# One sum for the best key pairs, query rows turned a slot later in two chunks, low queries first on VectorE

## The chip, the cores and the metric

The kernel runs on one core of one Trainium2 chip. Its engines are TensorE (PE, with its weight loads as PEld), VectorE (DVE), ScalarE (ACT), GpSimd (POOL) and SyncE (SP, which issues the DMAs). They run side by side and meet only at semaphores. The metric is device time in microseconds of one execution; each time below is of a whole execution of the kernel.

## The reference

Two transformer layers on x of [16, 128, 256]. The first has cross-attention and a mixture of experts, the second a recurrent mean with a layer norm, and then what this case is about: a product-key lookup beside a gated MLP. After the attention all tokens (16 batches of 128, 2048 in all) go through:

```python
# layer 0, experts (per token)
h = relu(flat @ shared_w1 + b1);  out = flat + h @ shared_w2 + b2
scores = sigmoid(flat @ centroids.T) + bias;  top 4 of 16 -> gating, normalised
rout += (relu(flat @ w1[e] + b1[e]) @ w2[e] + b2[e]) * gating[:, e]      # 16 experts
# layer 1, lookup and MLP
queries = (hidden @ W_q).reshape(2, n, 64)
routing = einsum('tnd,tdk->tnk', queries, keys)                 # 2 halves, 64 keys each
sx, sy = top 8 of each half
all_scores = (sx[:, :, None] + sy[:, None, :]).reshape(n, 64)   # the pairs
scores, pk = top_k(all_scores, 8)
ew = silu(x . down_embed[idx]) * softmax(scores)
out = mlp(x) + sum_k ew[k] * up_embed[idx[k]]
```

The pairs are 8 by 8 sums for each token.

## The kernel before

**Tiles and stages.** A first part, `front_phase` (lines 95 to 835), does the attention and takes some 275 us. The rest is `mlp_phase`. It splits the 2048 tokens into four chunks of 512 columns (four tiles of 128), numbered 0 to 3. For each chunk it goes through 25 hidden tiles (`UNITS`: 3 of the shared experts, 22 of the routed ones). I call one pass of that loop a slot: slot i of chunk j. In a slot TensorE does `up` of the tile four slots ahead (`AHEAD`; six matmuls of 512 columns), the side work, and `down` of the present tile (twelve of 256 columns). After the four chunks come 32 inner steps of the gated MLP (`gate_inner`, `up_inner`, `down_inner`), with the lookup's table in between.

**Every order is written out by hand.** Each engine has its own loop over the slots, with a function `side(j, i)` that names what is done beside the tiles in slot i, and every engine runs its list strictly in order. Semaphores do the rest. Values are kept as two 16-bit halves, high and low; ScalarE writes the high half, and VectorE (or GpSimd, for hidden tiles) the difference.

**The query rows.** In chunk j the finished rows of chunk j - 1 are mixed (three stages of VectorE, slots 1 to 16), GpSimd makes the reciprocal root in slot 17 (`mix_pow`), VectorE the shift in slot 18 (`query_shift`), ScalarE normalises the first tile in slot 18 (`normalise`, L1367), TensorE turns it in slot 19 (`turn`, L1141), ScalarE takes the high half in the same slot (`high`, L1378), and VectorE the low half one slot later (`low`, L1559). The other three tiles follow, a slot each. Turns use two banks by turns, and one waits for the low half of the one before the last. Also in these slots: VectorE's gate rows for the next chunk (L1599, slot 19) and their turn by TensorE (L1162, slot 21), ScalarE's copies of them (slot 21), and at the end of the chunk VectorE's `add_out` (L1618), four sums that empty the accumulators ps_o for TensorE's first `down` of the next chunk.

**The queries.** Two chunks later (chunk 2 for the tokens of chunk 0, chunk 3 for those of chunk 1) TensorE multiplies the turned rows by the query weights (L1212, slots 1 and 3) and by the keys (L1221, slot 5), all into one bank, ps_side. So the second query waits for VectorE's low half of the first (`query_low`, L1663, slot 2), and the keys for that of the second (slot 4).

**The pairs.** `best_pairs(h)` (the sums are L1693) runs in inner step 2 for the first eight batches and in step 18 for the rest, right after `best_of` (eight maxima of the keys). Behind it stand eight maxima of the pairs (L1697), a small subtraction (`lowered`, L1699), ScalarE's exponentials (`exponents`, L1456 and L1460, with a table load ahead), the sums and products of `pick_pairs` (L1717, L1718), `pick`, and `weigh` (L1734), whose weights TensorE turns (L1279). GpSimd's `lower_keys` (L1905) starts from the same maxima as the pairs.

Of the kernel before, what the change touches and what calls it, by code (L numbers as in the profile page):

```python
# [12 lines left out]
ALU = mybir.AluOpType  # L13
# [3 lines left out]
P = 128  # L17
# [931 lines left out]
def mlp_phase(nc, dram, t, w, x_t, scratch, routing, best):  # L949
# [25 lines left out]
    with ExitStack() as ctx:  # L975
# [116 lines left out]
        def turn_of_query(b):  # L1092

            j = b // TILES + 1
            return (2 * TILES * j + TILES if j < CHUNKS - 1 else TILES * (CHUNKS - 1 + j)) + b % TILES

        def rows_of(i):

            return P if i >= len(SHARED_M) else SHARED_M[i]
# [31 lines left out]
        def _(pe):  # L1131
# [159 lines left out]
            def side(j, i):  # L1291
                c = j - 2
                if c >= 0:
                    if i == 1:
                        query(c, 0)
                    if i == 3:
                        query(c, 1)
                    if i == 5:
                        keys(c)
                if j < CHUNKS - 1:  # L1300
                    if 1 <= i <= TILES:
                        turn(turn_of_route(TILES * (j + 1) + i - 1))
                    if i == 6:
                        router(j + 1)
                    if i == 21:
                        gates_turn(j + 1)
                if j > 0 and 19 <= i < 19 + TILES:
                    turn(turn_of_query(TILES * (j - 1) + i - 19))
                if j == CHUNKS - 1 and i == UNITS - 1:
                    query(CHUNKS - 2, 0)  # L1310

# [44 lines left out]
        def _(act):  # L1356
# [105 lines left out]
            def side(j, i):  # L1462
                c = j - 2
                if c >= 0:
                    if i == 1:
                        query_high(c, 0)
                    if i == 3:
                        query_high(c, 1)
                    if i == 5:
                        routes(c)  # L1470
                if j < CHUNKS - 1:
                    if 1 <= i <= TILES:
                        b = TILES * (j + 1) + i - 1
                        high(turn_of_route(b), b)
                    if i < TILES:
                        b = TILES * (j + 1) + i
                        normalise(turn_of_route(b), b)
                    if TILES < i <= 2 * TILES:
                        grow(TILES * (j + 1) + i - TILES - 1)
                    if i == 6:  # L1480
                        sigmoid(j + 1)
                    if i == 21:
                        gates_out(j + 1)
                        gates_high(j + 1)
                if j > 0:
                    if 19 <= i < 19 + TILES:
                        b = TILES * (j - 1) + i - 19
                        high(turn_of_query(b), b)
                    if 18 <= i < 18 + TILES:
                        b = TILES * (j - 1) + i - 18  # L1490
                        normalise(turn_of_query(b), b)
                if i in CUT_SLOTS:
                    k = CUT_SLOTS.index(i)
                    act.wait_ge(s["mlp_in"], 64 * (j + 1))
                    src, dst = mlp_quarter(j)[1][k]
                    act.activation(dst[0], src, ACT.Copy, scale=UP).then_inc(s["mlp_high"], 1)
                if j == CHUNKS - 1 and i == UNITS - 1:
                    query_high(CHUNKS - 2, 0)
# [57 lines left out]
        def _(dve):  # L1556
# [131 lines left out]
            def best_pairs(h):  # L1688

                rows, others = slice(h * HALF, (h + 1) * HALF), slice(NB + h * HALF, NB + (h + 1) * HALF)  # L1690
                dve.wait_ge(s["best"], SETS * (3 + h))
                for i in range(8):
                    dve.tensor_tensor(pairs[:, rows, i, :], best[:, others, :], best[:, rows, i:i + 1].broadcast_to([P, HALF, 8]),  # L1693
                                      ALU.add).then_inc(s["pairs"], 1)
                dve.wait_ge(s["pairs"], 8 * (h + 1))
                for b in range(h * HALF, (h + 1) * HALF):
                    dve.max(top[:, b, :], pairs[:, b]).then_inc(s["top"], 1)  # L1697
                dve.wait_ge(s["top"], (h + 1) * HALF)
                dve.tensor_tensor(lowered[:, rows], top[:, rows], top[:, rows, 0:1].broadcast_to([P, HALF, 8]), ALU.subtract).then_inc(s["lowered"], 1)  # L1699
# [50 lines left out]
                                             op0=ALU.mult, op1=ALU.add).then_inc(s["finished"], 1)  # L1750

            def side(j, i):
                if j > 0:
                    c = j - 1
                    if 1 <= i <= TILES:
# [14 lines left out]
                    if i == 22:  # L1770
                        gates_low(j + 1)
                c = j - 2
                if c >= 0:
                    if i == 2:
                        query_low(c, 0)
                    if i == 4:
                        query_low(c, 1)
                    if i == 12:
                        best_of(c)
                if j > 0 and 20 <= i < 20 + TILES:  # L1780
                    b = TILES * (j - 1) + i - 20
                    low(turn_of_query(b), b)
                if i - 1 in CUT_SLOTS:
                    k = CUT_SLOTS.index(i - 1)
# [219 lines left out]
```

## Time and profile before

| | us |
|---|---|
| median of 3 runs | 773.96 (772.69 to 775.58) |
| the profiled execution | 767.59 |
| its span | 765.8 |
| TensorE busy | 677.9 |
| VectorE busy | 557.3 |
| ScalarE busy | 446.9 |
| GpSimd busy | 282.5 |

A profile is one execution. Its span runs from the first to the last instruction, and 1.8 us lie around it. Starts in the rows below count from the span's start. A timeline row gives the start, the time to the end of the last of its instructions, how many there were, and in brackets the idle time of the engine before it with the operation that ended it. The ends of matmuls are modelled, and two groups in a row overlap in them by 0.17 us.

### The profile page before, as it was taken

The page shows a single profiled execution, that of the slowest core. Times are in us where ns is not written, and L with a number is a line of the kernel's source. Part 1 is how long each engine was busy: PE and PEld are TensorE (multiplying, and loading weights), DVE is VectorE, ACT ScalarE, POOL GpSimd, SP SyncE. Part 2 cuts the span into 40 slices and gives each one's busy share as a digit, 9 for nine tenths or more (in the row PEclk, how much of TensorE's full clock was granted, in tenths as well). Part 3 has the DMA queues.
Part 4 walks back from the last instruction along what each step waited for, and adds up shares of the span by engine and source line. Part 5 has one row for each costly group of instructions (what it writes and reads, how often), then busy time and mean ns, then how long its engine had stood idle before and what let it go on. Part 6 is the DMA issues. An engine that isn't in the chain of part 4 may idle for free.

```text
span 765.8 us, 14814 instructions
## 1 busy us (share of the span) xinstructions
PE 677.9 (89%) x5653; PEld 406.4 (53%) x5653; DVE 557.3 (73%) x1184; ACT 446.9 (58%) x810; POOL 282.5 (37%) x234
## 2 busy tenths in 40 slices
PE   3768777777878959999999999999999899999998
PEld 2543323332333326666766666666665565665665
DVE  5669989999789746554699369836964986749654
ACT  2126899989777957755855675566563424334232
POOL 4000145354230025644585348534742433122111
PEclk9957999999899979999999999999999999999999
DMA  4721343433321040001001000100000000000000
GB/s 146 227 65 55 98 135 108 119 110 100 107 67 32 11 157 16 2 1 49 1 1 42 8 1 1 45 5 1 2 2 1 0 1 29 1 29 1 28 1 28
DMA packets 38926, 35.12 MB, mean 46 GB/s; under 512 B 6180, under 2 KB 34376, under 8 KB 38728
## 3 DMA queue, kind: packets, MB, share of 16 engines
q1 hardware_dynamic: 38856, 34.17, 14.8%
q8 instruction: 45, 0.74, 0.4%
q14 instruction: 25, 0.20, 0.1%
HBM read 25.49 MB, written 8.68 MB: 45 GB/s over the span
## 4 chain that ended last, share of the span: by engine, by line
PE 53%; DVE 7%; issue 2%; ACT 2%; POOL 0%; DVEq 0%; ACTq 0%; POOLq 0%
PE ps_h L1178 15%; PE ps_o L1197 15%; PE ps_h L1229 6%; PE ps_o L1258 4%; PE ps_o L1287 3%; PE ps_turn L1229 2%; PE ps_turn L1272 2%; PE ps_side L1212 1%; PE ps_turn L1279 1%; PE ps_turn L1141 1%; DVE w L1693 1%; DVE act_h L1611 1%; PE ps_o L1193 1%; ACT act_h L1407 1%; DVE mix_stats L1623 1%
## 5 line engine op out<-in xcount | busy, mean ns | idle before, releaser
L685 DVE TENSOR_REDUCE neg_max<-scores 128x2 f32<-128x512 f32 x256 | 161.7, 681 | 24.5 <-PE scores L352 23.9
L1882 POOL TENSOR_TENSOR hidden<-act_h,hidden 128x512 f16<-128x512 f32 (+1 forms) x100 | 120.0, 1200 | 125.8 <-ACT hidden L1418 125.5
L562 ACT ACTIVATE probs<-scores_t 128x512 f32<-128x512 f32 x256 | 139.3, 602 | 36.0 <-PE scores_t L368 33.4
L1197 PE MATMUL ps_o<-w,hidden 128*128 128x256 f16 x1056 | 131.6, 273 | 0.0
L1178 PE MATMUL ps_h<-x_t,w 128*128 128x512 f16 x528 | 128.3, 379 | 0.0
L1611 DVE TENSOR_TENSOR act_h<-act_h,gates 128x512 f32<-128x512 f32 x88 | 71.5, 813 | 71.8 <-ACT act_h L1407 68.9
L1197 PEld LDWEIGHTS ps_o<-w,hidden 128*128 128x128 f16 x1056 | 103.2, 98 | 24.8
L1407 ACT ACTIVATE act_h<-ps_h,b 128x512 f32<-128x512 f32 x88 | 60.8, 690 | 86.1 <-PE ps_h L1178 85.3
L400 PE MATMUL sums<-probs,v_wide 128*32 128x256 f32 x1024 | 82.8, 410 | 9.5 <-ACT probs L562 9.3
L352 PE MATMUL scores<-stack 25*128 25x256 f16 x512 | 55.4, 296 | 33.2 <-DVE neg_max L685 27.0
L1888 POOL TENSOR_TENSOR hidden<-act_h,hidden 128x512 f16<-128x512 f32 x32 | 39.4, 1232 | 119.4 <-ACT hidden L1439 119.4
L1178 PEld LDWEIGHTS ps_h<-x_t,w 128*128 128x128 f16 x528 | 51.6, 98 | 43.7
L1418 ACT ACTIVATE hidden<-act_h 128x512 f16<-128x512 f32 (+1 forms) x100 | 62.1, 621 | 4.5 <-DVE act_h L1611 3.7
L822 POOL TENSOR_TENSOR stage<-stage,scale_of 128x1408 f32<-128x1408 f32 (+5 forms) x14 | 28.7, 2062 | 92.1 <-DMA stage<-in_L_ffn_routed_w_dram 75.2
L352 PEld LDWEIGHTS scores<-stack 25*128 25x128 f16 x512 | 15.6, 95 | 80.3 <-DVE neg_max L685 71.2
L368 PE MATMUL scores_t<-stack 27*128 27x256 f16 x512 | 52.5, 284 | 0.5 <-ACT probs L562 0.2
L1258 PE MATMUL ps_o<-down,hidden 128*128 128x256 f16 x384 | 47.0, 273 | 0.0
L1229 PE MATMUL ps_h<-x_t,gate 128*128 128x512 f16 x192 | 46.7, 379 | 0.0
L400 PEld LDWEIGHTS sums<-probs,v_wide 128*32 128x32 f32 x1024 | 22.7, 112 | 39.2 <-ACT probs L562 21.8
L1258 PEld LDWEIGHTS ps_o<-down,hidden 128*128 128x128 f16 x384 | 37.5, 98 | 9.4
L1439 ACT ACTIVATE hidden<-act_h 128x512 f16<-128x512 f32 x32 | 20.0, 624 | 33.4 <-DVE act_h L1685 33.4
L1433 ACT ACTIVATE w<-ps_h 128x512 f32<-128x512 f32 x32 | 18.9, 591 | 25.6 <-PE ps_h L1229 25.6
(211 smaller groups left out, 1097.4 us busy)
## 6 DMA issues: line engine op xcount, KB each, us to landing
parts_room<-part SPq DMA_DIRECT2D x48, 128.0 KB, 2.0
stack<-parts_room SPq DMA_DIRECT2D x64, 96.0 KB
stage<-in_L_ffn_routed_w_dram SPq DMA_DIRECT2D x8, 704.0 KB, 4.7
x<-in_x_dram SPq DMA_DIRECT2D x4, 512.0 KB, 7.8
context<-in_ctx_dram SPq DMA_DIRECT2D x4, 512.0 KB, 6.7
summary<-summary_room SPq DMA_DIRECT2D x1, 2048.0 KB, 7.6
out_dram<-x SPq DMA_DIRECT2D x8, 256.0 KB, 2.2
stage<-in_L_ffn_gate_w_dram SPq DMA_DIRECT2D x4, 256.0 KB, 3.2
```

Of the source, the lines that this page charges most:

```text
L352: mm = pe.matmul(scores[:, score_bank(n, u), tt * D:(tt + 1) * D], stack[rows_of, n % RING, 0, g, tt * P:(tt + 1) * P], stack[rows_of, n % ...
L400: mm = pe.matmul(sums[32 * r:32 * r + 32, gh, :], v_wide[:, n % 2, st, at:at + 32], probs[:, (4 * n + g) % 3, r, st, :], start=(gp == 0 an ...
L562: act.activation(probs[:, (4 * n + g) % 3, r], scores_t[:, (16 * n + u) % 3, :].rearrange("p (s t) -> p s t", s=ST), ACT.Exp, scale=HD ** ...
L685: dve.tensor_reduce(neg_max[:, n % 2, at:at + ST], scores[:, score_bank(n, u), :].rearrange("p (s t) -> p s t", s=ST), AX.X, ALU.max, nega ...
L1178: mm = pe.matmul(ps_h[0:rows, n % BANKS, :], lhs, x_t[:, b, c, j * CHUNK:(j + 1) * CHUNK], start=(k == 0 and c == 0), stop=(k == 2 and c = ...
L1197: mm = pe.matmul(ps_o[:, q // 2, q % 2, :], hidden[0:rows, n % BUFS, a, q * P:(q + 1) * P], rhs, start=(i == 0 and k == 0 and q % 2 == 0), ...
L1229: mm = pe.matmul(ps_gu[f % 2][which], w[name][:, a, c, i * P:(i + 1) * P], x_t[:, b, c, j * CHUNK:(j + 1) * CHUNK], start=(k == 0 and c == ...
L1258: mm = pe.matmul(ps_o[:, q // 2, q % 2, :], hidden[:, (FIRST + f) % BUFS, a, q * P:(q + 1) * P], w["down"][:, b, i * D:(i + 1) * D], start ...
L1407: act.activation(act_h[0:rows, n % BUFS], ps_h[0:rows, n % BANKS], ACT.Relu, bias=bias_of, scale=DOWN).then_inc(s["relu"], 1)
L1418: act.activation(hidden[0:rows, n % BUFS, 0], act_h[0:rows, n % BUFS], ACT.Copy).then_inc(s["h_high"], 1)
L1611: dve.tensor_tensor(act_h[:, n % BUFS], act_h[:, n % BUFS], gates[:, j % 2], ALU.mult).then_inc(s["gated"], 1)
L1882: pool.tensor_tensor(hidden[0:rows, n % BUFS, 1], act_h[0:rows, n % BUFS], hidden[0:rows, n % BUFS, 0], ALU.subtract).then_inc(s["h_low"], 1)
```

## The change

Three edits, all in `mlp_phase`.

1. In `best_pairs` eight sums of [128, 8, 8], one for each of the first half's best keys, become one of [128, 8, 8, 8], with both inputs stretched over the missing axis. The semaphore counts one in place of eight.
2. `query_turns(j)` gives the slot of the first query turn: 20 in chunks 1 and 2, still 19 in chunk 3. TensorE's `turn`, ScalarE's `high` and `normalise` and VectorE's `low` move with it, each a slot later. `query_shift` and the gate rows stay where they were.
3. In slots 2 and 4 of chunks 2 and 3 `query_low` stands first in VectorE's side work rather than behind the mix statistics and the low half of a turned tile.

```diff
+        def query_turns(j):
+            return 20 if j < CHUNKS - 1 else 19
...
-                if j > 0 and 19 <= i < 19 + TILES:
-                    turn(turn_of_query(TILES * (j - 1) + i - 19))
+                if j > 0 and 0 <= i - query_turns(j) < TILES:
+                    turn(turn_of_query(TILES * (j - 1) + i - query_turns(j)))
...
-                    if 19 <= i < 19 + TILES:
-                        b = TILES * (j - 1) + i - 19
+                    if 0 <= i - query_turns(j) < TILES:
+                        b = TILES * (j - 1) + i - query_turns(j)
                         high(turn_of_query(b), b)
-                    if 18 <= i < 18 + TILES:
-                        b = TILES * (j - 1) + i - 18
+                    if 0 <= i + 1 - query_turns(j) < TILES:
+                        b = TILES * (j - 1) + i + 1 - query_turns(j)
                         normalise(turn_of_query(b), b)
...
-                for i in range(8):
-                    dve.tensor_tensor(pairs[:, rows, i, :], best[:, others, :], best[:, rows, i:i + 1].broadcast_to([P, HALF, 8]),
-                                      ALU.add).then_inc(s["pairs"], 1)
-                dve.wait_ge(s["pairs"], 8 * (h + 1))
+                dve.tensor_tensor(pairs[:, rows], best[:, others, :].unsqueeze(2).broadcast_to([P, HALF, 8, 8]),
+                                  best[:, rows, :].unsqueeze(3).broadcast_to([P, HALF, 8, 8]), ALU.add).then_inc(s["pairs"], 1)
+                dve.wait_ge(s["pairs"], h + 1)
...
             def side(j, i):
+                if j > 1 and i in (2, 4):
+                    query_low(j - 2, i // 2 - 1)
                 if j > 0:
...
-                if c >= 0:
-                    if i == 2:
-                        query_low(c, 0)
-                    if i == 4:
-                        query_low(c, 1)
-                    if i == 12:
-                        best_of(c)
-                if j > 0 and 20 <= i < 20 + TILES:
-                    b = TILES * (j - 1) + i - 20
+                if c >= 0 and i == 12:
+                    best_of(c)
+                if j > 0 and 0 <= i - 1 - query_turns(j) < TILES:
+                    b = TILES * (j - 1) + i - 1 - query_turns(j)
                     low(turn_of_query(b), b)
```

How the instructions stand in a row, before and now. Lines of the new kernel are 3 or 4 higher from line 1097 to 1755.

TensorE in chunk 2, from the `up` of slot 19 on (L1178 is up, L1197 down, L1141 the turn of rows, L1162 that of the gate rows). Before:

```order
L1178 MATMUL ps_h<-x_t,w 128x512 x6
L1141 MATMUL ps_turn<-ident,normed 128x128 x2
L1197 MATMUL ps_o<-w,hidden 128x256 x12
L1178 MATMUL ps_h<-x_t,w 128x512 x6
L1141 MATMUL ps_turn<-ident,normed 128x128 x2
L1197 MATMUL ps_o<-w,hidden 128x256 x12
L1178 MATMUL ps_h<-x_t,ws 128x512 x6
L1162 MATMUL ps_side<-ident,gate_rows 128x128 x4
L1141 MATMUL ps_turn<-ident,normed 128x128 x2
L1197 MATMUL ps_o<-w,hidden 128x256 x12
L1178 MATMUL ps_h<-x_t,ws 128x512 x6
```

Now (L1182, L1201, L1145, L1166):

```order
L1182 MATMUL ps_h<-x_t,w 128x512 x6
L1201 MATMUL ps_o<-w,hidden 128x256 x12
L1182 MATMUL ps_h<-x_t,w 128x512 x6
L1145 MATMUL ps_turn<-ident,normed 128x128 x2
L1201 MATMUL ps_o<-w,hidden 128x256 x12
L1182 MATMUL ps_h<-x_t,ws 128x512 x6
L1166 MATMUL ps_side<-ident,gate_rows 128x128 x4
L1145 MATMUL ps_turn<-ident,normed 128x128 x2
L1201 MATMUL ps_o<-w,hidden 128x256 x12
L1182 MATMUL ps_h<-x_t,ws 128x512 x6
L1145 MATMUL ps_turn<-ident,normed 128x128 x2
```

The first turn of rows stands behind another down and up, and the one beside the gate rows is the second, not the third.

ScalarE in the same place, from the relu of slot 18 on (L1407 relu, L1418 the high half of a hidden tile, L1367 the normalise, L1378 the high half of turned rows). Before:

```order
L1407 ACTIVATE act_h<-ps_h,b 128x512
L1418 ACTIVATE hidden<-act_h 128x512
L1367 ACTIVATE normed<-x,shift,rstd 128x256
L1407 ACTIVATE act_h<-ps_h,b 128x512
L1418 ACTIVATE hidden<-act_h 128x512
L1378 ACTIVATE x_t<-ps_turn 128x2x128
L1367 ACTIVATE normed<-x,shift,rstd 128x256
L1407 ACTIVATE act_h<-ps_h,b 128x512
```

Now (L1411, L1422, L1371, L1382):

```order
L1411 ACTIVATE act_h<-ps_h,b 128x512
L1422 ACTIVATE hidden<-act_h 128x512
L1411 ACTIVATE act_h<-ps_h,b 128x512
L1422 ACTIVATE hidden<-act_h 128x512
L1371 ACTIVATE normed<-x,shift,rstd 128x256
L1411 ACTIVATE act_h<-ps_h,b 128x512
L1422 ACTIVATE hidden<-act_h 128x512
L1382 ACTIVATE x_t<-ps_turn 128x2x128
L1371 ACTIVATE normed<-x,shift,rstd 128x256
```

The first normalise has one more pair of hidden-tile operations ahead of it.

VectorE in slot 2 of chunk 2, from the gate product on (L1611; L1663 is the low half of the query, L1623 and L1625 the statistics). Before:

```order
L1611 TENSOR_TENSOR act_h<-act_h,gates 128x512
L1623 BN_STATS mix_stats<-x 128x6
L1625 BN_AGGR mix_moments<-mix_stats 128x2
L1559 TENSOR_TENSOR x_t<-ps_turn,x_t 128x2x128
L1663 SCALAR_TENSOR_TENSOR q_line<-ps_side,q_line 64x512
L1611 TENSOR_TENSOR act_h<-act_h,gates 128x512
```

Now (L1615, L1667, L1627, L1629):

```order
L1615 TENSOR_TENSOR act_h<-act_h,gates 128x512
L1667 SCALAR_TENSOR_TENSOR q_line<-ps_side,q_line 64x512
L1627 BN_STATS mix_stats<-x 128x6
L1629 BN_AGGR mix_moments<-mix_stats 128x2
L1563 TENSOR_TENSOR x_t<-ps_turn,x_t 128x2x128
L1615 TENSOR_TENSOR act_h<-act_h,gates 128x512
```

The query's low half comes right behind the gate product, and the statistics and the rows' low half behind it; slot 4 likewise.

VectorE in inner step 2, at the pairs (w is the room in the old expert weights that pairs, top and lowered lie in). Before:

```order
L1669 MAX best_keys<-routing 128x8 x8
L1693 TENSOR_TENSOR w<-best_keys 128x8x8 x8
L1697 MAX w<-w 128x8 x8
L1699 TENSOR_TENSOR w<-w 128x64
L1685 SCALAR_TENSOR_TENSOR act_h<-ps_h,w 128x512
```

Now:

```order
L1673 MAX best_keys<-routing 128x8 x8
L1696 TENSOR_TENSOR w<-best_keys 128x512
L1700 MAX w<-w 128x8 x8
L1702 TENSOR_TENSOR w<-w 128x64
L1689 SCALAR_TENSOR_TENSOR act_h<-ps_h,w 128x512
```

One row of 512 elements stands where eight of 64 stood.

## Rows read from the trace of the kernel before

**Rows 1.** the page, part 1: busy us (share of span) xinstructions
```profile
PE 677.9 (89%) x5653; PEld 406.4 (53%) x5653; DVE 557.3 (73%) x1184; ACT 446.9 (58%) x810; POOL 282.5 (37%) x234
```

**Rows 2.** TensorE's waits, 270 to 766 us: total us, times, longest us
```profile
PE ps_turn L1141 <- ACT normed L1367: 9.0, 5, 4.8
PE ps_turn L1279 <- DVE w L1734: 4.3, 4, 2.2
PE ps_side L1221 <- DVE q_line L1663: 1.5, 2, 0.8
PE ps_side L1212 <- DVE q_line L1663: 0.7, 2, 0.4
```

**Rows 3.** timeline of TensorE: start, us, operation [idle before <-releaser]
```profile
415.78 0.47 PE L1141 MATMUL ps_turn<-ident,normed 128*128 128x128 f32 x2 [1.06 <-ACT normed L1367]
...
431.81 1.46 PE L1178 MATMUL ps_h<-x_t,w 128*128 128x512 f16 x6
433.11 1.47 PE L1197 MATMUL ps_o<-ws,hidden 128*128 128x256 f16 x12
...
448.88 1.46 PE L1178 MATMUL ps_h<-x_t,w 128*128 128x512 f16 x6
451.17 0.64 PE L1221 MATMUL ps_side<-keys,q_line 128*128 128x64 f16 x16 [0.82 <-DVE q_line L1663]
...
488.73 1.46 PE L1178 MATMUL ps_h<-x_t,w 128*128 128x512 f16 x6
492.05 0.48 PE L1141 MATMUL ps_turn<-ident,normed 128*128 128x128 f32 x2 [1.86 <-ACT normed L1367]
```

**Rows 4.** timeline of VectorE, chunk 2, slots 18 and 19
```profile
490.16 1.11 DVE L1673 SCALAR_TENSOR_TENSOR shift<-moments,rstd 128x4 f32<-128x4 f32 x1
...
491.80 0.23 DVE L1586 TENSOR_TENSOR kept<-score,member 128x64 f32<-128x64 f32 x1
...
493.52 1.77 DVE L1599 TENSOR_SCALAR gate_rows<-kept,inverse 128x128 f32<-128x128 f32 x4
```

**Rows 5.** the page, part 5: one ScalarE operation, mean ns of one
```profile
L1418 ACT ACTIVATE hidden<-act_h 128x512 f16<-128x512 f32 (+1 forms) x100 | 62.1, 621 | 4.5 <-DVE act_h L1611 3.7
```

**Rows 6.** timeline of VectorE, start of chunk 2
```profile
432.03 1.41 DVE L1618 SCALAR_TENSOR_TENSOR x<-ps_o,x 128x256 f32<-128x256 f32 x4
...
440.76 0.69 DVE L1611 TENSOR_TENSOR act_h<-act_h,gates 128x512 f32<-128x512 f32 x1 [1.18 <-ACT act_h L1407]
...
442.34 0.73 DVE L1663 SCALAR_TENSOR_TENSOR q_line<-ps_side,q_line 64x512 f16<-64x512 f32 x1
...
448.27 0.69 DVE L1611 TENSOR_TENSOR act_h<-act_h,gates 128x512 f32<-128x512 f32 x1 [2.97 <-ACT act_h L1407]
```

**Rows 7.** timeline of VectorE, first call of the pairs
```profile
593.20 3.36 DVE L1693 TENSOR_TENSOR w<-best_keys 128x64 f32<-128x64 f32 x8
...
599.32 0.69 DVE L1717 TENSOR_TENSOR w<-routing 128x512 f32<-128x512 f32 x1 [0.40 <-ACT w L1460]
```

**Rows 8.** instructions of L1693: ns min/median/max, first and last start, forms
```profile
L1693 DVE TENSOR_TENSOR w<-best_keys x16: 210/213/1190, 593.2 to 690.5; 128x64 f32<-128x64 f32 x16
```

**Rows 9.** timeline of GpSimd beside the two calls
```profile
593.72 2.07 POOL L1905 TENSOR_TENSOR w<-routing,best_keys 128x512 f32<-128x512 f32 x2
...
688.85 1.15 POOL L1888 TENSOR_TENSOR hidden<-act_h,hidden 128x512 f16<-128x512 f32 x1
```

**Rows 10.** timeline of ScalarE beside the two calls
```profile
594.64 1.28 ACT L1456 ACT_TABLE_LOAD   x1
597.99 0.26 ACT L1456 ACTIVATE w<-w 128x64 f32<-128x64 f32 x1 [2.07 <-DVE w L1699]
...
692.20 0.26 ACT L1456 ACTIVATE w<-w 128x64 f32<-128x64 f32 x1 [2.37 <-DVE w L1699]
```

**Rows 11.** timeline of TensorE, the weights' turn after each call
```profile
605.29 0.66 PE L1279 MATMUL ps_turn<-ident,w 128*128 128x128 f32 x4 [2.21 <-DVE w L1734]
...
698.22 0.66 PE L1279 MATMUL ps_turn<-ident,w 128*128 128x128 f32 x4 [1.56 <-DVE w L1734]
```

## What the change does to the time, predicted

> **What bounds the kernel now.** The page's busy line comes first: TensorE is busy 89% of the 765.8 us span, VectorE 73% [rows 1]. So time can only go where TensorE stands still, and the next view is the list of whom it waits for after the attention part, from 270 us on [rows 2]. Four entries there belong to this change: 9.0 us on the normalised rows that it turns (five waits), 4.3 us on the table weights that VectorE makes (four waits), and 1.5 and 0.7 us on the low halves of the queries (two waits each).
>
> The timeline of TensorE shows where they lie. Its bracket counts idle from a modelled end: six up matmuls that start at 448.88 leave TensorE free 1.30 us later (431.81 to 433.11 is one such step), at 450.18, and the keys start at 451.17, a gap of 0.99 under a bracket of 0.82 [rows 3]. I add that 0.17 to each bracket, since the next start is what counts.
>
> **Turned rows one slot later.** A slot is one hidden tile: up, side work, down, about 2.6 us. In chunk 1 the first query turn stands with a bracket of 1.06, in chunk 2 with 1.86 [rows 3]; with 0.17 each that is 1.23 and 2.03. The releaser is ScalarE's normalise [rows 2], which needs VectorE's shift, and that ran from 490.16 to 491.27 in chunk 2 [rows 4]. Nothing about the shift moves, but the turn does: TensorE does down(19), up(24) and only then the turn. From 488.73 that is up to 490.0, down to 491.3, up to 492.6. ScalarE meanwhile does relu and the high half of the next tile first (the order rows show it), then the normalise: three operations of some 0.6 us each [rows 5] after up(23) at 490.2, with the shift ready at 491.27, so done by 492.05, 0.6 us ahead of TensorE. Both stalls go, 3.26 us.
>
> What is late next? First, the turn of the gate rows in slot 21. It used to follow the stall; now TensorE arrives in chunk 2 at 492.6 + 0.3 for the turn + 1.3 + 1.3 = 495.5. The gate rows began at 493.52 and took 1.77, to 495.29 [rows 4]. That would be just in time, but ScalarE no longer stalls, so it feeds GpSimd earlier: the subtraction of a hidden tile now starts near 491.5, over the product of two SBUF tiles at 491.80 [rows 4]. The trace shows such a VectorE product held to 1.19 us where 0.21 is usual while GpSimd ran [rows 8]. I put 0.8 us on the gate rows, so 0.6 us of wait in chunk 2, less 0.1 that the next turn gives back: -0.5. In chunk 1 the stall was 0.8 us shorter, TensorE arrives later against the same VectorE chain, and I take 0. Bounds: 0 to -1.0 for both.
>
> Second, VectorE's last low half is now in slot 24, straight ahead of the four sums that empty the accumulators. These took 1.41 us from 432.03, and TensorE needs two of them at 433.11 [rows 3, 6]: half of 1.41 later is 432.74. A low half in front, of the same 256 elements, costs a quarter of 1.41 or 0.35, and the last write some 0.1 more, so 433.2: 0.08 us late per chunk border, two borders, -0.16. If the high half from ScalarE came later still, up to -0.5. This part: 3.26 - 0.5 - 0.16 = **2.6 us** (1.8 to 3.3).
>
> **Low queries first.** In slots 2 and 4 of chunks 2 and 3 VectorE did statistics and a low half ahead of the query. In slot 2 of chunk 2 its gate product starts at 440.76 (after waiting for ScalarE, so VectorE is following, not leading), the query's low half of 0.74 only at 442.34 [rows 6]. Put first it starts at 441.4, 0.9 us earlier, and no wait of TensorE there is longer than 0.4 + 0.17 [rows 2]. In slot 4 the gate product is at 448.27, the low half would be at 448.9 to 449.6, TensorE free at 450.18 [rows 3, 6]. Chunk 3 has the same pattern. All four waits go: 1.5 + 0.7 + 4 x 0.17 = **2.9 us** (at least 2.3, if one keeps half a microsecond). The 0.7 us that the statistics and the low half of the rows lose is covered: the next turn uses the other bank, and VectorE waits for ScalarE ahead of both gate products, 1.18 and 2.97 us [rows 6]. If that cover were gone, it would cost 0.7 per slot, four times.
>
> **One stretched sum.** Eight sums of 64 elements took 3.36 us at 593.20, and the second call has the same eight; the single one has 512. Its nearest row is another sum of 512 with stretched rows, 0.69 us at 599.32 [rows 7]. But a group of eight alone would take some 1.4 us (the median is 0.21, and they overlap) [rows 8]; 2 us of the 3.4 are time in which GpSimd's two subtractions, 2.07 us from 593.72, alternate with them [rows 9]. So I count who holds what. First call: the new sum is released when GpSimd's tile ends near 593.7, ends at 594.3; GpSimd's pair then takes 594.3 to 596.35; the maxima and the small subtraction behind them took 1.43 (the sums ended at 596.56), so the eight maxima, which have one input, end at 595.5; the subtraction has two and must wait to 596.35. The exponential starts at 596.5 rather than 597.99 [rows 10]: 1.45 us. Second call: GpSimd's pair ended at 688.85, where its hidden tile began [rows 9]; the new sum stands between the two, from 687.8 to 688.4, and moves that tile to 689.45 to 690.6. The maxima end at 689.6, so the small subtraction waits for the tile, and the exponential starts at 690.75, also 1.45 us before 692.20 [rows 10]. All after the exponential moves along (key exponentials, pair sums, pick, weigh), and TensorE's gaps there are 2.21 + 0.17 and 1.56 + 0.17 [rows 11], so both gains reach it: **2.9 us**. Best case: the small subtraction slips in ahead of GpSimd, and the table load of ScalarE, 1.28 us from 594.64, ends last at 595.92 [rows 10]: 2.04, and no more than the whole gap of 1.73 in the second call; 3.5 with a little lost there. Worst case, a sum of twice 0.69: 1.4 in all.
>
> By the Trainium skill (VectorE: DVE Perf Modes, "The TRN2 errata") each VectorE instruction pays a fixed part, (N + 151) cycles at 0.96 GHz, so eight sums cost 1.79 us and one 0.69; an estimate by that alone is 1.1 us per call. The trace agrees on the single durations, but the call took three times as long. The GPSIMD Engine Reference ("Key points") says that GpSimd contends with VectorE instructions of two SBUF inputs, which fits the 1.19 us row. By the fixed part alone the whole sum would be 2.6 + 2.9 + 2.2 = 7.7 us.
>
> **Sum.** 2.6 + 2.9 + 2.9 = 8.4 us. The profiled execution took 767.59 (span 765.8 and 1.8 around it), so it would be 759.2; the median of the three runs is 773.96, 6.4 above that one execution, and I subtract the same from it: **765.6 us**. Ends of the terms: 1.8 + 2.3 + 1.4 = 5.5 and 3.3 + 2.9 + 3.5 = 9.7, so 764.3 to 768.5; the three runs spread by 2.9, so I widen by a good microsecond.
>
> **The rivals.**
> 1. The waits only change place in the turns: TensorE meets the gate rows or the next normalised rows, and nothing of 2.6 is left. For it: VectorE goes from the shift to the gate rows without a pause. Against: the shift is ready 1.3 us ahead of the new turn [rows 4]. 773.96 - 5.8 = 768.2. Chance 0.12.
> 2. GpSimd does not stand in the way and everything is at its best end: 773.96 - 9.7 = 764.3. Chance 0.14.
> 3. More is given back at the borders and in the gate rows than I count, and one query wait stays: 5 us, 769.0. Chance 0.08.
> 4. Slower: the stretched sum is slow, because both inputs repeat elements and one jumps back every eight. VectorE would hold TensorE at 605.29 and 698.22. It decides from 3.4 + 5.5 / 2 = 6.1 us per sum, where it eats the other two parts. At the pace of the slowest row, 1.19 per 64 elements, it takes 9.5 and costs 12.2 - 5.5 = 6.7 us: 780.7. Against: the sum at 599.32 also repeats elements and took 0.69 [rows 7]. Chance 0.03.
> 5. VectorE's new order does nothing measurable, since the median of before carries 6 us that no trace explains and can move by itself: within 0.5%. Chance 0.05.
>
> The forecast has the remaining 0.58. A measurement of this kernel tells about 0.5% (3.9 us) from no change, so faster means under 770.1. That holds for the forecast and rivals 1 and 2, and for most of 3: 0.87; same 0.10; slower 0.03. The range 762.8 to 769.5 takes in the forecast, rivals 1 and 2 and the end of the third, with the spread of the runs.
>
> **What would show each step.** Turns: the rows of TensorE on the normalised rows near 417 and 492 without a bracket, a bracket of 0.3 to 0.7 at the gate rows' turn in chunk 2 only, and the accumulators' sums after a low half with less than 0.2 us of gap. Queries: no bracket at the four places, the list of waits without q_line. Sum: one row of 0.6 to 1.3 us twice; exponentials 1.45 us earlier against the weights' turn; brackets of about 0.75 and 0.1 in place of 2.21 and 1.56. The prediction is wrong if the turn in slot 20 waits for ScalarE, if the new sum takes over 2 us, or if VectorE falls behind in slots 6 to 18 so that gaps come back there.

## The result, and the profile after

The changed kernel took 761.2 us in the median of four runs (760.08 to 764.5); the kernel before, beside it, 773.33 (770.57 to 775.58, four runs). The ratio is 0.9886, with a 95% interval of 0.985 to 0.9922: faster, by 1.1%. The forecast was 765.6 against 773.96, a ratio of 0.9892. The medians lie 12.1 us apart, more than the traces can explain: the first turn of rows, where the part that the change touches begins, stood anywhere from 279.4 to 286.2 us in the traces of this study, whatever the kernel. So the ratio and the distances inside a trace are what I argue from; the ratio on the 773.96 of the forecast is 765.1, inside my range, while 761.2 as it stands lies 1.6 below its lower end.

The profiled execution took 760.08 us with a span of 758.3, 7.5 less than before. Its first part was 1.37 us longer (first turn of rows at 280.88, before at 279.51), so what follows is 8.9 us shorter, where 8.4 was forecast. Busy time, the page's part 1:

```profile
PE 679.2 (90%) x5653; PEld 408.5 (54%) x5653; DVE 553.6 (73%) x1170; ACT 447.2 (59%) x810; POOL 284.1 (37%) x234
```

TensorE's work is the same as in [rows 1]; VectorE has the 14 instructions less that two calls of one sum save. TensorE's waits from 270 us on (total us, times, longest us):

```profile
PE ps_turn L1145 <- ACT normed L1371: 6.1, 3, 4.8
PE ps_turn L1283 <- DVE w L1737: 1.3, 4, 0.6
```

Beside [rows 2], the normalised rows fell from 9.0 to 6.1, the table weights from 4.3 to 1.3, and the entries for q_line are gone.

**Turned rows.** TensorE in chunk 2, from the down of slot 19 on, in the timeline:

```profile
488.71 1.47 PE L1201 MATMUL ps_o<-w,hidden 128*128 128x256 f16 x12
490.02 1.46 PE L1182 MATMUL ps_h<-x_t,w 128*128 128x512 f16 x6
491.31 0.39 PE L1145 MATMUL ps_turn<-ident,normed 128*128 128x128 f32 x2
...
494.14 0.60 PE L1166 MATMUL ps_side<-ident,gate_rows 128*128 128x128 f32 x4
```

No bracket stands at the turn, where [rows 3] had 1.86, nor at the gate rows' turn, where I had forecast 0.6. VectorE and GpSimd beside it tell why:

```profile
490.49 0.94 DVE L1590 TENSOR_TENSOR kept<-score,member 128x64 f32<-128x64 f32 x1
...
492.93 0.87 DVE L1603 TENSOR_SCALAR gate_rows<-kept,inverse 128x128 f32<-128x128 f32 x4
```

```profile
490.19 1.16 POOL L1882 TENSOR_TENSOR hidden<-act_h,hidden 128x512 f16<-128x512 f32 x1 [0.26 <-ACT hidden L1422]
493.81 1.61 POOL L1882 TENSOR_TENSOR hidden<-act_h,hidden 128x512 f16<-128x512 f32 x1 [2.46 <-ACT hidden L1422]
```

The product `kept` was held as forecast, 0.94 for the 0.23 of [rows 4]. But the gate rows, 1.77 before [rows 4], took 0.87: GpSimd's next tile began only as they ended. In the kernel before, one ran beside them:

```profile
493.08 1.54 POOL L1882 TENSOR_TENSOR hidden<-act_h,hidden 128x512 f16<-128x512 f32 x1 [1.82 <-ACT hidden L1418]
```

The chunk's border, VectorE and then TensorE:

```profile
432.12 0.41 DVE L1563 TENSOR_TENSOR x_t<-ps_turn,x_t 128x256 f16<-128x256 f32 x1
432.45 1.40 DVE L1622 SCALAR_TENSOR_TENSOR x<-ps_o,x 128x256 f32<-128x256 f32 x4
```

```profile
431.89 1.46 PE L1182 MATMUL ps_h<-x_t,w 128*128 128x512 f16 x6
433.34 1.36 PE L1201 MATMUL ps_o<-ws,hidden 128*128 128x256 f16 x11
```

The last row is cut short by the end of the view; the group has twelve matmuls. The four sums now have the low half ahead of them, and down starts 1.45 after up, where it took 1.30 [rows 3]: 0.15 lost, 0.08 forecast.

**Queries.** TensorE at both places of chunk 2, without a bracket (0.39 and 0.82 before):

```profile
442.90 1.46 PE L1216 MATMUL ps_side<-x_t,query 128*128 128x512 f16 x6
...
448.56 1.46 PE L1182 MATMUL ps_h<-x_t,w 128*128 128x512 f16 x6
449.86 0.63 PE L1225 MATMUL ps_side<-keys,q_line 128*128 128x64 f16 x16
```

**Pairs.** VectorE and GpSimd at the first call:

```profile
588.58 1.12 DVE L1696 TENSOR_TENSOR w<-best_keys 128x512 f32<-128x512 f32 x1
589.73 1.11 DVE L1700 MAX8 w<-w 128x8 f32<-128x64 f32 x8
590.88 0.84 DVE L1702 TENSOR_TENSOR w<-w 128x64 f32<-128x64 f32 x1
```

```profile
588.00 1.16 POOL L1888 TENSOR_TENSOR hidden<-act_h,hidden 128x512 f16<-128x512 f32 x1 [3.11 <-ACT hidden L1443]
589.11 2.53 POOL L1905 TENSOR_TENSOR w<-routing,best_keys 128x512 f32<-128x512 f32 x2
```

The sum takes 1.12 us for 3.36 [rows 7], the maxima take 1.11 beside GpSimd as they do elsewhere, and the small subtraction (L1702) ends at 591.72, just behind GpSimd's pair (591.64). The second call: sum 1.18, subtraction 0.93. TensorE's turns of weights:

```profile
599.04 0.66 PE L1283 MATMUL ps_turn<-ident,w 128*128 128x128 f32 x4 [0.57 <-DVE w L1737]
...
690.68 0.66 PE L1283 MATMUL ps_turn<-ident,w 128*128 128x128 f32 x4 [0.27 <-DVE w L1737]
```

2.21 and 1.56 [rows 11] became 0.57 and 0.27.

**A measure for the experiments.** The expectations below count from TensorE's first turn of rows to the end of the span. That count has a part in it that varies by itself: from the first turn of rows to the turn of the gate rows in chunk 0, where no edit changes anything, it is 12.61 and 13.03 us in two traces of the kernel before, and 12.5 to 13.4 in all. So I take instead the distance from TensorE's turn of the gate rows in chunk 0 to its last group of downs. Before:

```profile
292.12 0.60 PE L1162 MATMUL ps_side<-ident,gate_rows 128*128 128x128 f32 x4
...
759.49 2.78 PE L1258 MATMUL ps_o<-down,hidden 128*128 128x256 f16 x24
```

After:

```profile
293.50 0.60 PE L1166 MATMUL ps_side<-ident,gate_rows 128*128 128x128 f32 x4
...
751.95 2.78 PE L1262 MATMUL ps_o<-down,hidden 128*128 128x256 f16 x24
```

That is 467.37 and 458.45, 8.92 less. I call it the distance.

### The profile page after: what moved, and what is told of

Read it like the earlier page. It is cut to its first block, busy times and chain, and to the rows that moved or that the text cites. A ratio compares the mean times of both kernels' runs of the same rounds, so it can differ in the third digit from the quotient of the medians.

```text
span 758.3 us, 14800 instructions
## 1 busy us (share of the span) xinstructions
PE 679.2 (90%) x5653; PEld 408.5 (54%) x5653; DVE 553.6 (73%) x1170; ACT 447.2 (59%) x810; POOL 284.1 (37%) x234
## 4 chain that ended last, share of the span: by engine, by line
PE 57%; DVE 3%; ACT 1%; issue 1%; POOL 0%; DVEq 0%; ACTq 0%; POOLq 0%
PE ps_h L1182 17%; PE ps_o L1201 17%; PE ps_h L1233 6%; PE ps_o L1262 4%; PE ps_o L1291 3%; PE ps_turn L1233 2%; PE ps_turn L1276 2%; PE ps_side L1216 1%; PE ps_turn L1283 1%; PE ps_turn L1145 1%; PE ps_o L1197 1%; POOL rstd L1942 0%; DVE w L1721 0%; DVE w L1737 0%; PE ps_side L1158 0%
## 5 line engine op out<-in xcount | busy, mean ns | idle before, releaser
L1201 PE MATMUL ps_o<-w,hidden 128*128 128x256 f16 x1056 | 131.6, 273 | 0.0
L1182 PE MATMUL ps_h<-x_t,w 128*128 128x512 f16 x528 | 128.3, 379 | 0.0
L1615 DVE TENSOR_TENSOR act_h<-act_h,gates 128x512 f32<-128x512 f32 x88 | 71.5, 813 | 67.6 <-ACT act_h L1411 64.8
L1201 PEld LDWEIGHTS ps_o<-w,hidden 128*128 128x128 f16 x1056 | 103.2, 98 | 24.9
L1411 ACT ACTIVATE act_h<-ps_h,b 128x512 f32<-128x512 f32 x88 | 60.8, 691 | 85.7 <-PE ps_h L1182 85.0
L1182 PEld LDWEIGHTS ps_h<-x_t,w 128*128 128x128 f16 x528 | 51.6, 98 | 43.7
L1422 ACT ACTIVATE hidden<-act_h 128x512 f16<-128x512 f32 (+1 forms) x100 | 62.1, 621 | 5.6 <-DVE act_h L1615 3.9
L1449 ACT ACTIVATE w<-ps_turn 128x512 f32<-128x512 f32 x16 | 9.6, 597 | 43.0 <-PE ps_turn L1276 43.0
```

Source lines behind the costliest of these rows:

```text
L1182: mm = pe.matmul(ps_h[0:rows, n % BANKS, :], lhs, x_t[:, b, c, j * CHUNK:(j + 1) * CHUNK], start=(k == 0 and c == 0), stop=(k == 2 and c = ...
L1201: mm = pe.matmul(ps_o[:, q // 2, q % 2, :], hidden[0:rows, n % BUFS, a, q * P:(q + 1) * P], rhs, start=(i == 0 and k == 0 and q % 2 == 0), ...
L1411: act.activation(act_h[0:rows, n % BUFS], ps_h[0:rows, n % BANKS], ACT.Relu, bias=bias_of, scale=DOWN).then_inc(s["relu"], 1)
L1422: act.activation(hidden[0:rows, n % BUFS, 0], act_h[0:rows, n % BUFS], ACT.Copy).then_inc(s["h_high"], 1)
L1615: dve.tensor_tensor(act_h[:, n % BUFS], act_h[:, n % BUFS], gates[:, j % 2], ALU.mult).then_inc(s["gated"], 1)
```

## The experiments

The theory: three independent removals of waits, worth 2.6, 2.9 and 2.9 us, the eight pair sums being slow because GpSimd's subtractions, which read two tiles from SBUF as they do, hold each of them. The rivals: waits that only change place, and eight sums that are slow by their number alone.

| kernel | ratio to before (95%) | distance, us | less than before |
|---|---|---|---|
| the kernel before, again | 0.9998 (0.9974 to 1.0022) | 467.37 | 0.00 |
| pairs alone | 0.9963 (0.9934 to 0.9992) | 464.45 | 2.92 |
| eight sums, GpSimd behind them | 0.9954 (0.9927 to 0.998) | 465.12 | 2.25 |
| turns alone | 0.9953 (0.9927 to 0.9979) | 464.33 | 3.04 |
| low queries alone | 0.9976 (0.9951 to 1.0001) | 466.12 | 1.25 |
| low queries alone, again | 1.0001 (0.9982 to 1.002) | 466.14 | 1.23 |
| low queries and pairs | 0.9966 (0.9944 to 0.9988) | 463.23 | 4.14 |
| the whole change | 0.9886 (0.985 to 0.9922) | 458.45 | 8.92 |
| the whole change, again | 0.9891 (0.9859 to 0.9924) | 458.44 | 8.93 |
| after, GpSimd behind the sum | 0.9875 (0.9851 to 0.9899) | 458.63 | 8.74 |
| after, turns later in chunk 3 too | 0.9867 (0.9842 to 0.9893) | 457.55 | 9.82 |
| after, low half behind the border sums | 0.9881 (0.9847 to 0.9916) | 458.19 | 9.18 |
| after, both of these | 0.9885 (0.9854 to 0.9915) | 457.26 | 10.11 |

The distance repeats to 0.02 us in the three kernels that ran twice. In four traces (turns alone, low queries and pairs, turns later in chunk 3 too, low half behind the border sums) the turn at which it starts had waited 1.66 or 1.67 us, and the group behind it starts 0.47 later rather than 0.44, so their distances are 0.03 too long. The medians can't part kernels that are 1 us apart.

**Pairs alone** (edit 1 on the kernel before).

```diff
-                for i in range(8):
-                    dve.tensor_tensor(pairs[:, rows, i, :], ...).then_inc(s["pairs"], 1)
-                dve.wait_ge(s["pairs"], 8 * (h + 1))
+                dve.tensor_tensor(pairs[:, rows], ...).then_inc(s["pairs"], 1)
+                dve.wait_ge(s["pairs"], h + 1)
```

> Only the stretched sum, on the kernel before. Theory one (the parts are separate, each worth the TensorE gaps that it closes): the brackets at the two turns of weights fall from 2.21 and 1.56 to about 0.6 and 0.3, the other gaps of the kernel before stay, and the time from the first turn of rows to the end falls by 2.9 us (486.3 to 483.4), 0.4% of the whole. Theory two (the parts share a cause, VectorE being late, so that one alone gives more or less than its own gaps): the brackets at the queries or the turned rows change as well, or the sum of the three parts alone differs from 8.9 us by more than 1.

TensorE's brackets at the weights are 0.57 and 0.27, every other one is as before (0.39, 0.83, 0.31 and 0.73 at the queries and keys, 1.05 and 1.87 at the turned rows), and the distance falls by 2.92: the term of 2.9 stands.

**Eight sums, GpSimd behind them.** The kernel before with one wait changed: GpSimd starts `lower_keys` after the sums, not after the maxima.

```diff
-                    pool.wait_ge(s["best"], SETS * (3 + h))
+                    pool.wait_ge(s["pairs"], 8 * (h + 1))
```

> The kernel before, its eight sums kept, but GpSimd's two subtractions start only when the sums are done. If the eight sums pay for GpSimd (my count), the group takes 1.9 us in the first call (it still waits for GpSimd's hidden tile) and 1.4 in the second instead of 3.36 and 3.52, and the turns of weights come 0.5 to 1.5 us earlier, although not one instruction is saved. If they pay for their own fixed parts, the group stays at 3.4 us and the kernel does not get faster, or gets slower by the later subtractions, up to 2 us per call.

VectorE's eight sums in the two calls:

```profile
595.72 1.60 DVE L1693 TENSOR_TENSOR w<-best_keys 128x64 f32<-128x64 f32 x8
...
688.83 1.16 DVE L1693 TENSOR_TENSOR w<-best_keys 128x64 f32<-128x64 f32 x8
```

In the second call GpSimd did nothing beside them: 1.16 us. In the first its hidden tile ran from 595.13 to 596.28: 1.60. The brackets fell from 2.21 to 1.27 and from 1.56 to 0.25. So 2.25 us are gained with all eight instructions kept, by keeping GpSimd's pair away from them; merging them into one sum gains 2.92. The two are different ways to most of the same gain, and the number of instructions by itself is the smaller part of the matter: undisturbed, eight sums take 1.16 and one 0.68 (next experiment).

**After, GpSimd behind the sum.** The same wait in the changed kernel.

```diff
-                    pool.wait_ge(s["best"], SETS * (3 + h))
+                    pool.wait_ge(s["pairs"], h + 1)
```

> The changed kernel with GpSimd's two subtractions behind the stretched sum. By my count the sum itself takes 0.69 us in the second call instead of 1.18 (nothing of GpSimd's is beside it), and still about 1.1 in the first, where a hidden tile of GpSimd's is; the exponential starts up to 0.7 us earlier in the second call. The turn of weights there waits only 0.27 us, so TensorE gains at most 0.3 us, the whole within 0.5 us of the changed kernel. If the stretched sum is slow in itself, it stays at 1.1 to 1.2 us in both calls.

```profile
587.98 1.12 DVE L1696 TENSOR_TENSOR w<-best_keys 128x512 f32<-128x512 f32 x1
...
680.62 0.68 DVE L1696 TENSOR_TENSOR w<-best_keys 128x512 f32<-128x512 f32 x1
```

Undisturbed the sum takes 0.68 us, the time of its neighbour in [rows 7]; stretching both inputs costs nothing beside that one. The first call still has the hidden tile beside it. Yet the first bracket grew to 0.79: GpSimd's pair ends 0.22 later against TensorE, and the small subtraction ends with it. With one sum the wait on GpSimd no longer pays.

**Turns alone** (edit 2 on the kernel before).

```diff
+        def query_turns(j):
+            return 20 if j < CHUNKS - 1 else 19
...
-                if j > 0 and 19 <= i < 19 + TILES:
+                if j > 0 and 0 <= i - query_turns(j) < TILES:
...
```

> Only the turned rows one slot later. Theory one: brackets 1.06 and 1.86 gone, nothing at the gate rows, because VectorE makes them in 0.9 instead of 1.8 us once GpSimd's subtraction no longer runs beside them; 0.15 us lost at each of two chunk borders; the time from the first turn of rows to the end falls by 3.2 us (to 483.1). Theory two: the waits at the queries, which come after it in the next chunk, grow, and less than 2.5 us is left.

No bracket is left at a turn of rows in chunks 1 and 2, none at the gate rows there, and those at the queries and keys did not grow (0.40, 0.83, 0.31, 0.73), which theory two needed; the distance is 3.04 less, against 2.6 forecast. From the first turn of rows to the end it is only 2.3 less (484.0), as the stretch ahead of the distance was 0.7 longer in this trace. The trace shows there what the gate rows' hold can be. At the start of the expert part, where the edit changes nothing, VectorE and TensorE:

```profile
290.58 2.45 DVE L1603 TENSOR_SCALAR gate_rows<-kept,inverse 128x128 f32<-128x128 f32 x4
```

```profile
293.18 0.63 PE L1166 MATMUL ps_side<-ident,gate_rows 128*128 128x128 f32 x4 [1.67 <-DVE gate_rows L1603]
```

GpSimd's two hidden tiles ran from 290.31, for 2.44 us. In the first trace of the kernel before the same four took 0.87 and ended as GpSimd began. That wait of 1.66 or 1.67 stands in four of the fourteen traces and in none of the others.

**After, turns later in chunk 3 too.**

```diff
-            return 20 if j < CHUNKS - 1 else 19
+            return 20
```

> The changed kernel with the turned rows of chunk 3 a slot later too. Theory one: the bracket of 0.69 at the first turn there goes, but slots 21 to 23 have no up matmuls, so each turn comes 1.6 us after the last while ScalarE needs a relay of high half and normalise; brackets of 0.6 appear at two or three of them, and the last low half is ahead of the query that TensorE wants in slot 24. Between 0.3 us faster and 1.5 us slower than the changed kernel. A simple theory, that a slot later is a wait less everywhere, gives 0.9 to 1.5 us faster.

Of two brackets in chunk 3, 0.69 and 0.61, the first is gone and nothing new stands behind it: 0.90 us less than the changed kernel.

**After, low half behind the border sums.**

```diff
-                if j > 0 and 0 <= i - 1 - query_turns(j) < TILES:
+                if j > 0 and 0 <= i - 1 - query_turns(j) < (TILES if j == CHUNKS - 1 else TILES - 1):
...
                 if i == 0 and j > 0:
                     add_out(j - 1)
+                if i == 0 and j > 1:
+                    low(turn_of_query(TILES * (j - 1) - 1), TILES * (j - 1) - 1)
```

> The changed kernel with the last low half of chunks 1 and 2 behind the four sums that empty the accumulators, not ahead of them. The first down matmuls of chunks 2 and 3 start 1.30 us after the up before them instead of 1.45: 0.3 us faster in all, seen in the trace only. If the low half is not the cause of the 0.15 us, they stay.

```profile
437.86 1.46 PE L1182 MATMUL ps_h<-x_t,w 128*128 128x512 f16 x6
439.16 1.04 PE L1201 MATMUL ps_o<-ws,hidden 128*128 128x256 f16 x8
```

The last row is again cut by the end of the view. Down starts 1.30 after up again, and 0.26 us are gained at two borders: the loss there was the low half ahead of the sums.

**Low queries alone** (edit 3 on the kernel before).

```diff
             def side(j, i):
+                if j > 1 and i in (2, 4):
+                    query_low(j - 2, i // 2 - 1)
...
-                if c >= 0:
-                    if i == 2:
-                        query_low(c, 0)
-                    if i == 4:
-                        query_low(c, 1)
-                    if i == 12:
-                        best_of(c)
+                if c >= 0 and i == 12:
+                    best_of(c)
```

> Only the low queries first. Theory one: the four brackets at queries and keys (0.39, 0.82, 0.31, 0.72) are gone, those of the turned rows stay at 1.06, 1.86 and 0.7, and the time from the first turn of rows to the end falls by 2.9 us (to 483.4). Theory two: TensorE arrives earlier at the turned rows of chunk 2 while VectorE does not, so the bracket of 1.86 grows by up to the 1.5 us saved in that chunk, and only some 1.4 us are left.

All four waits are gone, those at the turned rows stay (1.06 and 1.85, so nothing changed place), and the trace gains 2.9 us up to 606 us. Then it loses 1.67. TensorE there:

```profile
606.24 0.66 PE L1279 MATMUL ps_turn<-ident,w 128*128 128x128 f32 x4 [2.21 <-DVE w L1734]
606.73 1.92 PE L1229 MATMUL ps_h<-x_t,up 128*128 128x512 f16 x6
608.44 2.73 PE L1258 MATMUL ps_o<-down,hidden 128*128 128x256 f16 x12
611.00 1.46 PE L1272 MATMUL ps_turn<-table_down,x_t 128*128 128x512 f16 x6
```

The twelve downs take 2.73 where 1.47 is usual. By stretches of 4 us (busy us of each engine, then the granted clock, DMA share and GB/s) the clock is below full:

```profile
604.00:608.00 4.00, 1.79 (x10) 1.02 (x10) 3.93 (x8) 1.71 (x3) 2.48 (x2) 0.95 0.00 0
608.00:612.00 4.00, 4.00 (x19) 2.46 (x18) 3.40 (x9) 0.00 (x0) 0.72 (x1) 0.63 0.00 0
```

From 608 to 610 us it is 0.50, the level of 1.2 GHz; up to 607, through the wait of 2.21 us and 0.8 us behind it, it is 1.00. In the kernel before the clock stays at 1.00 behind the same wait.

**Low queries alone, again.** No edit.

> The kernel with the low queries first alone, once more. Its first profiled execution had none of the four waits, yet lost 1.67 us behind the turn of the weights that waits 2.21 us for VectorE in the first table part: the granted clock of TensorE fell to half for some 3.4 us there, and did not in the kernel before, where the same wait is as long. Theory: that loss comes by chance, in some executions and not in others, and has nothing to do with the edit; then it is there or not in this profile, and the median is 2 to 3 us below the kernel before (ratio 0.996 to 0.9975). Rival: the edit brings it each time; then it is in this profile again and the ratio is 0.9978 or more.

The same loss, 1.68, at the same place. TensorE there, by 4 us:

```profile
600.00:604.00 4.00, 1.80 (x10) 0.95 (x10) 3.91 (x8) 1.71 (x3) 2.48 (x2) 0.91 0.00 0
604.00:608.00 4.00, 4.00 (x20) 2.40 (x19) 3.45 (x9) 0.00 (x0) 0.72 (x1) 0.66 0.00 0
```

The ratio of 1.0001 is even worse than 1.2 us would make it (0.9984), which its interval holds. Both signs that the expectation names for its rival are there; the theory of a loss by chance wanted a ratio of 0.9975 at most.

**Low queries and pairs** (edits 3 and 1, the two diffs above together).

> Low queries first and the stretched sum, turned rows as before. Theory: the two do not touch each other, and the stretched sum shortens the wait of 2.21 us to 0.57 us, behind which the clock fell; so no fall of the clock at the first table turn, no waits at queries and keys, brackets of 0.57 and 0.27 us, and 5.8 us less than before from the first turn of rows on (ratio 0.991 to 0.9935). Rival: the clock falls there all the same, and 4.2 us are left (ratio 0.9945).

Neither theory had it right. The fall at the weights is gone with the long wait, but the clock fell behind the other long one, at the turn of rows in chunk 2:

```profile
493.53 0.47 PE L1141 MATMUL ps_turn<-ident,normed 128*128 128x128 f32 x2 [1.86 <-ACT normed L1367]
493.84 2.41 PE L1197 MATMUL ps_o<-w,hidden 128*128 128x256 f16 x12
496.05 2.24 PE L1178 MATMUL ps_h<-x_t,w 128*128 128x512 f16 x6
```

```profile
492.00:496.00 4.00, 2.47 (x14) 1.95 (x15) 3.86 (x9) 2.45 (x5) 2.18 (x2) 0.78 0.03 3
496.00:500.00 4.00, 4.00 (x24) 2.49 (x22) 1.73 (x7) 1.68 (x4) 0.49 (x2) 0.80 0.68 226
```

The granted clock is 0.78 and 0.80 in these two stretches. By the starts that follow them the downs cost 0.90 and the ups 0.78 more, 1.68 in all once again: 5.82 forecast, 4.14 measured. That is the rival's 4.2, but with the fall at another place.

**The kernel before, again.** No edit.

> The kernel before once more, for a second trace of it. The kernel with low queries first alone lost 1.68 us of its gain in both of its traces, to a granted clock of one half behind the wait of 2.21 us at the first turn of weights. If that comes with the edit, this trace shows a clock of 1.00 behind its waits of 1.86 and 2.21 us, as the first did, and 486.3 us from the first turn of rows to the end. If it comes by chance in any kernel that has these long waits, it may be here too, as some 3.4 us at a clock of 0.50 behind one of the two, and 488.0 us. Ratio to itself 0.998 to 1.002.

A clock of 1.00 in every stretch behind its waits of 1.85 and 2.21, and the same distance to 0.01. So the three traces with the low queries moved and a wait of 1.85 us or more left show one fall each. Five traces with such a wait and the low queries where they were show none: the two of the kernel before, pairs alone (1.87), turns alone (2.20) and the eight sums with GpSimd behind them (1.86). Three of three against none of five speaks for a fall that comes with edit 3 and not by chance; how an edit at the queries brings it on 80 us later, or in the one kernel 40, no run here shows.

**The whole change, again.** No edit.

> The changed kernel once more, on the chip of the next one. The same waits as in its first profile: 0.69 and 0.61 us at turns of rows in chunk 3, 0.57 and 0.27 us at turns of weights; ratio 0.986 to 0.990.

The same waits, and 458.44.

**After, both of these** (the turns in all chunks and the low half behind the border sums).

> The changed kernel with chunk 3's query turns one slot later too, and the last low query of a chunk behind the output sums of the border. Theory: the two gains seen apart add up: 0.9 us in chunk 3 (the wait of 0.69 us gone) and 0.15 us at each of two borders, so 1.2 us less than the changed kernel from the first turn of rows to the end; that is 0.16 percent, so the two medians may not tell it, and the traces do. Rival: the border's low query now comes late for the chunk's keys or for the mixing of the finished tiles, and a wait of 0.1 to 0.5 us stands there.

The distance is 1.19 us less than that of the changed kernel, 0.90 and 0.26 added up, and no new wait stands anywhere, against the rival. It is the best version by the traces; the medians on the same chip, 760.71 and 761.39, agree in sign and prove nothing by themselves.

## Why the prediction held, and where it missed

**What bounds the kernel.** TensorE's gaps did. The gains of the three edits, 3.04 (turns alone), 2.91 (read at the four places in the changed kernel) and 2.92 (pairs alone), add up to the 8.9 measured, so beyond the 0.30 at the borders nothing that was freed came back elsewhere.

**Turned rows: the mechanism was right, one term was not.** Forecast 2.6, measured 3.04. The two stalls went, 3.26, and the two first turns, not waited for any more, take 0.08 less each. The step that failed is "I put 0.8 us on the gate rows ... -0.5". I read 1.77 us as what they cost and put a hold by GpSimd on top; but 1.77 held one already, and without it they take 0.87. The hold went to `kept`, as I wrote, and the gate rows were free in time, so the term is 0. TensorE came for them at 494.14, as the sum had it (495.5 less the 1.3 us by which this trace is early there), and they had ended at 493.80. The borders cost 0.15 each for the 0.08 forecast, and the border experiment ties that to the low half. 3.26 + 0.16 - 0.30 makes 3.12, 0.08 more than measured; 0.03 of that is the start of that trace's distance, and the rest is spread too thinly to name.

**Low queries.** Forecast 2.9, measured 2.91 in the changed kernel (0.56, 0.99, 0.47 and 0.89 at the four places). What I did not see is that this edit alone is worth 1.2 us, as a fall of the clock takes the rest. The forecast has no term for the clock. The changed kernel has neither of the two waits behind which it fell, as the other two edits remove them, and shows no fall in either trace; that the sum of three terms held in spite of this was luck.

**One stretched sum.** Forecast 2.9, measured 2.92, but not evenly: 1.64 and 1.29 for 1.45 and 1.45. The chain I counted is there: in the first call the sum ends, with the 4.62 us added by which the trace is early there, at 594.32 (forecast 594.3), GpSimd's pair at 596.26 (596.35), the maxima at 595.46 (595.5), the exponential starts at 596.37 (596.5). It is 1.6 us early in both calls. In the second TensorE's bracket stops at 0.27, about where it is in the two table turns that no pairs precede (0.24 and 0.25), so 1.29 reaches it. An estimate by the fixed part that the Trainium skill states (VectorE: DVE Perf Modes, "The TRN2 errata") makes eight sums 1.79 us and one 0.69. The trace agrees for the one (0.68) and not for the eight, which took 1.16 undisturbed, as they overlap. The Trainium skill (GPSIMD Engine Reference, "Key points") says that GpSimd contends with VectorE instructions of two SBUF inputs. That was the better guide: moving GpSimd alone, with the eight sums kept, gained 2.25 us.

**The rivals.** The waits did not change place (1), GpSimd did stand in the way, as the small subtraction shows (2), the borders gave back 0.30 and no query wait stayed (3), the sum was not slow (4: it took 1.12 and 1.18, far from 6.1), and the gain was measurable (5). The forecast's total, 8.4 for 8.92, erred low by the gate rows' term. The median of 773.96 that I subtracted from was high: later medians of the kernel before were 770.4 to 771.0, and the one beside the result 773.33.

## What to carry to other kernels

Before adding a hold by another engine to a duration from the trace, look at what ran beside that very row: it may contain the hold. Where VectorE and GpSimd read SBUF together here, one long instruction lost less than eight short ones, and the order of the two engines was worth more than the number of instructions. Price edits that leave a long wait of TensorE in place with care: in three of eight such traces the clock fell behind one and took 1.7 us, over half of what edit 3 frees.

## What the runs showed of the hardware

- Four TENSOR_SCALARs on tiles of 128x128 take 0.87 us alone, 1.77 with a GpSimd subtraction of 1.54 us beside them, 2.45 beside two that took 2.44 together. A sum of 512 elements took 0.68 alone and 1.12 to 1.18 beside GpSimd. Eight sums of 64 took 1.16 alone, 1.60 beside one hidden tile of GpSimd's, and 3.36 and 3.52 beside its pair and a hidden tile. Eight maxima took 1.11 in each of these calls.
- The same wait of TensorE of 2.21 us was followed by a granted clock of 0.50 in both traces of low queries alone and by 1.00 in both of the kernel before, whose TensorE differs only by four more waits of 0.3 to 0.8 us earlier. With the pairs changed as well, the clock fell behind the wait of 1.86 us instead, which has 1.00 behind it in pairs alone. The fall cost 1.67 or 1.68 each time. Why it comes with the low queries moved and not without stays open; no experiment here tried to place it.
